# Second attention: value sums of two key tiles issued together in every second period

### What is the reference?

```python
# B=1, N=2048, C=128, 16 heads of 8
score = jnp.einsum('bhnd,bhmd->bhnm', q, k) / SCALE + bias[None]   # SCALE = 8 ** -0.5
attn = jax.nn.softmax(score, axis=-1)
out = jnp.einsum('bhnm,bhmd->bhnd', attn, v)
return out @ Wp.T + bp
```

### What does the change do?

In a period with an odd key tile the sums of two key tiles are issued one behind the other, those of three and of two periods back; in a period with an even key tile none are issued. Before, each period issued those of two periods back. Buffers, waits and all other matmuls stay as they are.

```diff
                         b_tile(u, kt, second)
-                        if step == 0 and u * NT + kt >= SUM_LAG:
-                            back = u * NT + kt - SUM_LAG
-                            sum_tile(back // NT, back % NT)
+                        if step == 0 and kt % 2 == 1 and u * NT + kt > SUM_LAG:
+                            for back in (u * NT + kt - SUM_LAG - 1, u * NT + kt - SUM_LAG):
+                                sum_tile(back // NT, back % NT)
                     if kt == TURN_AT and u + 1 < NU:
                         turn_maxima(u + 1)
```

### What did one profiled run look like?

The page is one execution under the profiler, slowest core; times in us unless marked ns, Lnnn a source line. Parts: engine busy times, 40 slices in busy tenths (PEclk is TensorE's granted clock), DMA queues, the critical chain, the costliest instruction groups (busy, mean ns, idle before and its releaser), DMA issues. The chain is left out here.

```text
span 1140.2 us, 18421 instructions
## 1 busy us (share of the span) xinstructions
PE 936.0 (82%) x6446; PEld 320.7 (28%) x6450; DVE 824.8 (72%) x1682; ACT 680.2 (60%) x1372; POOL 86.3 (8%) x291
## 2 busy tenths in 40 slices
PE   2300579998656799999999999999999999997988
PEld 1200345666522111111111111111111111115556
DVE  6200545595654799999999999999999999606553
ACT  2300023355450048888888888888888888895320
POOL 5000111121230000000000000000000000002000
PEclk9755555599775559999999999999999999999899
DMA  8546352001023100000000000000000000001000
GB/s 200 147 54 86 62 60 28 3 5 23 1 74 98 50 1 1 1 1 2 1 1 1 2 1 2 1 2 1 2 1 2 1 2 1 2 1 48 1 10 28
DMA packets 24630, 28.74 MB, mean 25 GB/s; under 512 B 5176, under 2 KB 20120, under 8 KB 24440
## 3 DMA queue, kind: packets, MB, share of 16 engines
q1 hardware_dynamic: 24542, 27.60, 12.2%
HBM read 16.69 MB, written 4.22 MB: 18 GB/s over the span
## 5 line engine op out<-in xcount | busy, mean ns | idle before, releaser
L1179 DVE TENSOR_REDUCE rawmax<-ps 128x1 f32<-128x1024 f32 x512 | 603.1, 1220 | 42.5 <-PE ps L614 38.6
L937 ACT ACTIVATE QA<-ps 128x512 f32<-128x512 f32 x1024 | 529.0, 627 | 79.9 <-PE ps L635 77.2
L614 PE MATMUL ps<-KA,QA 51*128 51x512 bf16 x1024 | 324.7, 403 | 43.9 <-DMA QA<-big 16.7
L635 PE MATMUL ps<-QA,KA 54*128 54x512 bf16 x1024 | 336.8, 387 | 3.7 <-ACT QA L937 1.5
L646 PE MATMUL ps<-QA,V 128*9 128x512 f32 x2048 | 268.8, 597 | 3.4 <-ACT QA L937 1.3
L614 PEld LDWEIGHTS ps<-KA,QA 51*128 51x128 bf16 x1024 | 60.0, 95 | 374.9 <-DVE rawmax L1179 322.1
L1081 DVE CUSTOM_DVE_ANT_0 ring<-ps,maskA 96x128 f32<-96x128 f32 x352 | 79.9, 282 | 108.6 <-PE ps L508 107.5
L862 ACT ACTIVATE ring<-ps 128x384 f32<-128x384 f32 x88 | 43.1, 490 | 172.9 <-PE ps L524 172.5
L508 PE MATMUL ps<-KA,QA 96*96 96x128 bf16 (+1 forms) x352 | 50.3, 289 | 78.4 <-DMA KA<-k_kept 76.7
L635 PEld LDWEIGHTS ps<-QA,KA 54*128 54x128 bf16 x1024 | 74.0, 93 | 106.0 <-ACT QA L937 101.4
L508 PEld LDWEIGHTS ps<-KA,QA 96*96 96x96 bf16 (+1 forms) x352 | 34.3, 166 | 98.8 <-issue 81.2
(11 more groups left out here) (147 smaller groups left out, 673.1 us busy)
## 6 DMA issues: line engine op xcount, KB each, us to landing
KA<-k_kept SPq DMA_DIRECT2D x12, 260.0 KB
QA<-q_kept SPq DMA_DIRECT2D x12, 256.0 KB
KA<-big SPq DMA_DIRECT2D x48, 64.0 KB
QA<-big SPq DMA_DIRECT2D x48, 64.0 KB
QA<-in_zeros SPq DMA_DIRECT2D x1, 2880.0 KB
KA<-in_zeros SPq DMA_DIRECT2D x1, 2730.0 KB
QA<-mrow SPq DMA_DIRECT2D x127, 3.0 KB, 1.7
q_kept<-big SPq DMA_DIRECT2D x4, 384.0 KB, 19.6
```

Of the source, the lines that this page charges most:

```text
L614: mm = pe.matmul(ps[:, 2 * (k % 2) + i, :], QA1[r0:r0 + ROWS_A, j, q0:q0 + P], KA1[r0:r0 + ROWS_A, j, k0:k0 + CHUNK], start=True, stop=True)
L635: pe.matmul(ps[:, ring_bank(r), :], KA1[r0:r0 + ROWS_B, j, PAD + kt * P:PAD + (kt + 1) * P], QA1[r0:r0 + ROWS_B, j, q0:q0 + CHUNK], start= ...
L937: act.activation(PR1[:, (kt % 4) * HG + hh, :], ps[:, ring_bank(r), :], ACT.Exp, scale=HD ** 0.5)\
L1179: v.tensor_reduce(rawmax[:, u % 2, col:col + 1], ps[:, 2 * (k % 2):2 * (k % 2) + 2, :], AX.XY, ALU.max)\
```

### How long did it take before?

| what | value |
|---|---|
| time, median of three runs | 1137.83 us |
| the profiled execution's own time / its span | 1141.97 us / 1140.2 us |
| PE (TensorE) busy | 936.0 us (82%) |
| DVE (VectorE) busy | 824.8 us (72%) |
| ACT (ScalarE) busy | 680.2 us (60%) |
| sum matmuls, L646 | 2048 records, mean 597 ns |

### Did it help?

Run time went up by 10.4%.

The kernel after took 1257.26 us (median of four runs, 1253.59 to 1264.27 us), the kernel before, on the same chip, 1141.99 us (median of four, 1135.09 to 1157.39 us). The ratio is 1.1039 with a 95% interval of 1.0948 to 1.113: slower by about a tenth. This ratio and those further on leave out every run that is over 1.5% above the fastest of its kernel, here the 1157.39 us of the kernel before. The profiled execution has a span of 1255.2 us, where the one before had 1140.2 us.

A forecast was written before the change was run, and what follows sets the result against it. The prediction took VectorE's reductions to set the pace; 0.7 to 0.9 us lost in each of about 118 pairs gave 83 to 106 us, so 1138 + 90 = 1228 us, 8 times in 10 between 1203 and 1250.

The forecast's parts named there:

- the starved VectorE: In the odd period the doubled burst outlasts VectorE's two buffered A tiles; it runs dry and can't win the loss back.
- 0.7 to 0.9 us in each pair, 83 to 106 us: Net loss in each pair of periods with A tiles, about 118 of 128, totalling 83 to 106 us.
- the second tile's sums: Between the odd period's first and second step, the added sums cost 0.9 to 0.98 us.
- the first step's last B tile no longer waits for ScalarE: Ahead of the burst a 0.30 us wait should vanish, starting the burst 0.1 to 0.2 us sooner.
- TensorE's clock: In the changed stage, the forecast sum held no term for a change of TensorE's clock.
- ScalarE also dries out, but its eight exponentials of 4.1 us fit into a pair of 5.5 us: During the burst ScalarE's idle grows, but about 4.1 us of exponentials still fit into a 5.5 us pair.
- consecutive sums overlap so well that the second tile is nearly free: In the burst, the second tile costs no more than the switch saved: 1138 to 1130 us; within 1% given 0.05.
- VectorE sets the pace without a gap: Where the change acts, VectorE's reductions of A tiles follow one another, idling only 10.8 us in 440.
- The slack: Before the change, the second step's A tile is complete at 705.53, VectorE wants it at about 705.54: nearly zero.

### Why was the prediction wrong?

The direction and the mechanism of the starved VectorE were right, the size was not: 1228 us was forecast, with 1203 to 1250, and 1257.26 us was measured. The forecast rise was 90 us, the measured one 115 us.

**The main cause.** The sums of two key tiles, one behind the other, hold TensorE for 1.83 us between two A tiles instead of 0.98 us, and VectorE, with two A tiles buffered, runs dry: it idles 0.81 us in every pair of periods, and the pair takes 5.42 us instead of 4.75. Over the 118 pairs that make A tiles this is 0.67 x 118 = 79 us of the stage's 100.7 us. When the same two tiles' sums stood in the same period with an A tile between them, VectorE idled 0.29 us in a pair and the stage was only 18.0 us longer than before. When each period had one tile's sums, only later by a period, the stage was 616.2 us where it had been 616.0. Most of the rest of the 100.7 us is the clock's, see below.

**The step "0.7 to 0.9 us in each pair, 83 to 106 us" was slightly too large:** 0.67 us and 79 us were measured, 11 less than the 90 us that the forecast added. Its two parts came out at 0.85 us for the second tile's sums (0.9 to 0.98 forecast) and 0.18 us won back, because the burst starts 0.54 us behind the first step's A matmul where it started 0.72 us behind it: the first step's last B tile no longer waits for ScalarE, as forecast, and starts 0.23 us behind that A matmul where it started 0.41 us behind it. 0.85 - 0.18 = 0.67 us.

**The step that failed is a term that the sum put at nothing: TensorE's clock.** All durations in the forecast were taken at the full clock, since the granted clock was 1.00 throughout the middle of the stage before. With the change it fell from 2.4 to 1.2 GHz again and again. A burst then took 3.22 us instead of 1.83, and VectorE's wait 2.45 us instead of 0.81. 14 such waits at 1.64 us more are 23 us. 79 + 23 = 102 us, beside 100.7 us measured for the stage. With these two terms the sum would have given 1138 + 102 = 1240 us, still inside the forecast's range: the 11 us too much in the pairs had covered half of the missing clock term, which was luck, and what carried the time beyond 1250 us is the later start told below. Ahead of the falls TensorE had waited in each even period for VectorE and ScalarE; it was busy for 83 of 100 us where it had been busy for 96. With a second issue of each B matmul put into those waits the falls vanished, all of them, VectorE's 0.81 us stayed, and the stage took 690.4 us, 26.3 us less. The Trainium skill, "TensorE: Matmul & The Clock Gate", section "A second HAM failure mode: psum-queue depth-cycling", describes a kernel whose TensorE sits idle for moments between groups of matmuls as it cycles through PSUM banks, so that its clock goes back and forth between the two levels; this case's trace agrees, with the clock at 0.98 on average from 600 to 700 us and 14 long waits.

**What lies ahead of the changed stage.** Of the 115 us between the two profiled spans, 15.6 us are a later start of the stage (429.2 us for 413.6), in code that is the same in both. There, too, the clock was lower: 0.64 on average from 200 to 300 us, where it was 0.82. In the other traces the stage began between 397.0 and 430.1 us, and the latest of these starts, with a clock of 0.62 from 200 to 300 us, belongs to the kernel that had one tile's sums in each period, three periods back; its stage was as short as before. So such a start comes without the paired sums. Why the clock differs there from run to run, how much of the difference is in the timed ratio, and whether any of it is the change's doing, stays open. The range of 1203 to 1250 us had room for one of the two terms, the clock in the stage or the later start, but not for both.

**"ScalarE also dries out, but its eight exponentials of 4.1 us fit into a pair of 5.5 us" had the right outcome by a reason that was too short:** it counted ScalarE's work and not its waits. By taking the maxima over half of the elements, VectorE's reductions fell to 0.69 us and it paced nothing any more, yet the pair was still 5.19 us: the ring of three B banks then held the stage, with ScalarE idle for 1.17 us behind each burst. With half of the exponentials' columns left out instead, the pair stayed at 5.42 us. With both halves left out it fell to 4.41 us, at the same burst of 1.83 us. So two starvations stand side by side, 0.23 us per pair apart.

**The rival "consecutive sums overlap so well that the second tile is nearly free" did not come true:** the second tile added 0.85 us to 0.98 us.

**"VectorE sets the pace without a gap" was not exact.** After the change the reductions of four ready tiles started 1.13 us apart, (4.62 - 1.22) / 3; before, 1.189 us apart. The lone burst of 0.98 us was already costing VectorE about 0.06 us per tile, in waits too short to show as rows of their own in the merged timeline. The slack was not nearly zero but a little below it. This had no effect on the sum, since the forecast counted from the times at which VectorE was really seen to start. Nor did it help afterwards: the pair grew by just what TensorE's path from the first step's A matmul to the second step's grew, from 704.92 - 703.22 = 1.70 us to 705.57 - 703.20 = 2.37 us.

### What carries over to other kernels?

When one engine feeds two others in one program order, ask of each long burst whether it is shorter than the work that the others have buffered, less the time to make the next tile; grouping work that saves a switch here and there lengthens exactly that gap, and an engine that was busy throughout has little spare time in which to win the loss back. Keep an A tile between the two bursts, and most of the loss is gone: here 18.0 us were left of 100.7. Reckon all feeders: relieving the engine that waits most visibly may uncover a second wait just behind it, as here at 5.19 us behind 5.42. And when a change makes TensorE wait more, put a term for its clock into the sum, or try filler matmuls in the waits. Compare the stage that the change touches, and not whole times alone: here the code ahead of it scattered by 33 us.

### What did the runs show of the hardware?

More TensorE work made the kernel faster. The second issue of each B matmul in the even periods raised TensorE's busy time from 83.4 to 93.6 us in 100 and took 26.3 us off the stage: behind the stage's start no burst ran at half clock any more.

Short falls of the clock came with TensorE's waits. The two kernels in which it waited most from 600 to 700 us, the kernel after (busy for 83.4 us) and the one that left out half of the exponentials (79.0 us), had 16 and 15 bursts at half clock. With half of the maxima left out there were three. In the kernel before, with the sums three periods back, with an A tile between the two tiles' sums, with the filler matmuls and with both halves left out there was none behind the stage's start.

The price of a fall can be read from the mean clock where its low stretch lies on the path: one burst between 600 and 700 us ran at half clock, the mean of 0.98 means about 2 us lost of 100 (an estimate), and VectorE's wait behind that burst was 2.44 us for 0.81, 1.63 us more.
